# A transformer tower in one kernel: three routed parts of experts, an unrouted last unit, and at most three indirect transfers under way

## What was changed

The kernel is laid out anew.

- Products are plain float32 on 64 rows, the two batches of a unit on the two row halves of the array, with no high and low parts. Mixing takes both batches (128 x 1024) in one VectorE instruction.
- h stays transposed (channels on partitions) through the first two layers; the mean is taken off by a matmul with a centring matrix; sigmoids come from tanh, biases are added in the VectorE products.
- Units 0, 1 and 2 are each a routed part: 24 groups, 16 blocks of an expert each of their own (weights known ahead) and 16 shared blocks per part whose weights are loaded by their owner's number. 48 scatters and 48 gathers. Rows in DRAM are 64 wide, not 128.
- The last unit isn't routed: all 16 experts run on all its tokens (32 dense items of 256 tokens x 2 batches), with the inputs of w2 scaled by the token's weight for the expert, and the sum held in PSUM.
- GpSimd waits before each indirect transfer until the third one before it has landed.
- Routed items begin at beat 66, beside the last unit's state-space part; dense items come behind them, and the combining of routed parts among them.

```diff
-PART_UNITS = ((0, 1), (2,), (3,))
+PART_UNITS = ((0,), (1,), (2,))
...
-FFN_BEAT = 76
-FFN_RATE = 2
+FFN_BEAT = 66
+
+FFN_RATES = (2, 2, 0, 1, 2, 2, 5, 4, 3, 4, 1, 4, 3, 2, 4, 4, 2, 4, 3, 4, 4, 4, 6, 1)
+POOL_ORDER = ("s0", "s1", "s2", "g0", "g1", "g2")
+PIECES = 4
+WEIGHT_BUFS = 8
+RES_BUFS = 4
+
+UNDER_WAY = 3
+GIVEN_LOADS = 4
...
+AHEAD = (0, 0, 0, 0, 0, 0, 0, 0)
+EARLY = sum(GROUPS[:-1])
...
+COMBINE_AFTER = (31, 35, 39, 47, 49, 53)
...
+            def scatter(u):
+                pool.wait_ge(zeroed, 16 * PARTS)
+                pool.wait_ge(norm_done[1], u + 1)
+                pool.wait_ge(slot_done, u + 1)
+                for i in range(UT):
                     for k in range(2):
+                        n = 2 * i + k
+                        if n >= UNDER_WAY:
+                            pool.wait_ge(scattered[u][n % UNDER_WAY], 16 * (n // UNDER_WAY))
                         pool.indirect_dma_start(
+                            out=slots_dram[PART_OF[u]], out_offset=bass.IndirectOffsetOnAxis(ap=slot_i[:, u, k, i:i + 1], axis=0),
+                            in_=n2[:, u % 2, i, :], in_offset=None).then_inc(scattered[u][n % UNDER_WAY], 16)
+
+            def gather(u):
+                r = PART_OF[u]
+                for i in range(RES_BUFS):
+                    pool.wait_ge(stored[i], 16 * (sum(GROUPS[:r + 1]) // RES_BUFS))
+                for i in range(UT):
                     for k in range(2):
+                        m, n = divmod(2 * i + k, 2 * LAST_TILES)
+                        landed = gathered[u * COMBINES + m]
+                        if n >= UNDER_WAY:
+                            pool.wait_ge(landed[n % UNDER_WAY], 16 * (n // UNDER_WAY))
+                        elif m >= 1:
+                            ahead = 2 * LAST_TILES + n - UNDER_WAY
+                            pool.wait_ge(gathered[u * COMBINES + m - 1][ahead % UNDER_WAY], 16 * (ahead // UNDER_WAY + 1))
                         pool.indirect_dma_start(
+                            out=back_v[:, u, i, k, :], out_offset=None, in_=results_dram[r],
+                            in_offset=bass.IndirectOffsetOnAxis(ap=slot_i[:, u, k, i:i + 1], axis=0)
+                        ).then_inc(landed[n % UNDER_WAY], 16)
+
+            for name in POOL_ORDER:
+                if name[0] == "s":
+                    scale_rows(int(name[1]))
+                    scatter(int(name[1]))
+                else:
+                    gather(int(name[1]))
 
...
             def norm_squares(which, u):
+                s.wait_ge(cen_done[which], u + 1)
+                if which == 0 and u >= 1:
+                    s.wait_ge(var_done[1], u)
+                if which == 1:
+                    s.wait_ge(var_done[0], u + 1)
+                bank = (turn[:, :], side[:, 1, :])[which]
+                if u == LAST:
+                    s.activation(squares[:, :, :].rearrange("p i d -> p (i d)"), bank, ACT.Square).then_inc(squared[which], 1)
+                    return
+                for i in range(UT):
+                    last = s.activation(squares[:, i, :], bank[:, i * D:(i + 1) * D], ACT.Square, accum_out=stats[:, which, 0, i:i + 1])
+                last.then_inc(var_done[which], 1)
+
+            def take_raw(u):
+                if u >= 2:
+                    wait_landed(s, scattered[u - 2], 2 * UT)
+                s.activation(n2[:, u % 2].rearrange("p i d -> p (i d)"), side[:, 1, :], ACT.Copy).then_inc(raw_taken, 1)
 
...
+            def scores(step):
+                u, j = divmod(step, STEPS)
+                hh, th = unit_of(u)
+                if step == 0:
+                    pe.wait_ge(kq_done, 2)
+                if step == 4:
+                    pe.wait_ge(kq_done, 3)
+                if step == STEPS:
+                    pe.wait_ge(kq_done, 4)
+                if step == 2 * STEPS:
+                    pe.wait_ge(kq_done, 8)
+                if step >= 2:
+                    pe.wait_ge(mixed_done, step - 1)
+                for b in range(BH):
+                    mm = pe.matmul(ring[:, 2 * (step % 2) + b, :], kq[rows_b(b), hh, 0, j * P:(j + 1) * P],
+                                   kq[rows_b(b), hh, 1, th * CW:(th + 1) * CW], start=True, stop=True)
+                mm.then_inc(scores_done, 1)
+
+            def pv(step):
+                u, j = divmod(step, STEPS)
+                pe.wait_ge(mixed_done, step + 1)
+                if step == 0:
+                    pe.wait_ge(v_done, 2)
+                if step == 2 * STEPS:
+                    pe.wait_ge(v_done, 4)
+                if j == 0 and u >= 1:
+                    pe.wait_ge(relu_done, 2 * u)
+                for b in range(BH):
+                    mm = pe.matmul(acc[rows_b(b), :], v[:, u // 2, j, b, :], mixed[:, step % MIX_BUFS, b, :],
+                                   start=j == 0, stop=j == JT - 1)
+                mm.then_inc(pv_done, 1)
+
...
+            def product(col, done):
+                for b in range(BH):
+                    mm = pe.matmul(side[:, b, :], wssm_sb[rows_b(b), col:col + CH], nT[rows_b(b), :], start=True, stop=True)
+                mm.then_inc(done, 1)
+
+            def product_d(u):
+                pe.wait_ge(nT_done, u + 1)
+                if u == 0:
+                    pe.wait_ge(ld_small, 64)
+                    pe.wait_ge(kq_done, 8)
+                    pe.wait_ge(gate_w_done, 1)
+                else:
+                    pe.wait_ge(logits_done, u)
+                    pe.wait_ge(h_done, u)
+                product(D0, d_done)
+
...
+            def turn_h(u):
+                pe.wait_ge(raw_taken, u + 1)
+                pe.wait_ge(var_done[1], u + 1)
+                for t in range(TT):
+                    mm = pe.transpose(side[:, 1, t * P:(t + 1) * P], hT[:, u % 2, t * P:(t + 1) * P], ident[:, :])
+                mm.then_inc(h2_done, 1)
+
+            def count(u):
+
+
+                pe.wait_ge(chosen_done, u + 1)
+                pe.wait_ge(nT_done, u + 2)
+                if u == ROUTED_UNITS - 1:
+                    counted[0] = 1
+                    if n_results[0] > 0:
+                        pe.wait_ge(res_read, n_results[0])
+                picked = chosen[:, :, :].rearrange("p i e -> p (i e)")
+                n = UT * NE
+                pe.matmul(turn[:, 0:n + NE], before[:, :], picked, start=True, stop=False)
+                for i in range(1, UT + 1):
+                    mm = pe.matmul(turn[:, i * NE:n + NE], ones[:, :], picked[:, 0:n + NE - i * NE], start=False, stop=i == UT)
+                mm.then_inc(count_done, 1)
+
+            def owner_rows(u):
+                r = PART_OF[u]
+                pe.wait_ge(spread_done, r + 1)
+                if r == PARTS - 1:
+                    counted[0] = 2
+                    if n_results[0] > 0:
+                        pe.wait_ge(res_read, n_results[0])
+                pe.matmul(turn[0:1, 256:256 + SHARED[r]], owner_col[0:SHARED[r], :], ident[0:SHARED[r], 0:SHARED[r]],
+                          start=True, stop=True).then_inc(owner_row, 1)
+
...
+            def hidden(p, q):
+
+                n = ITEMS[p][1]
+                r, g = part_and_group(n)
+                k = SHARED_NO.get(n)
+                if n == 0 and q == 0:
+                    pe.wait_ge(ld_w12, 32)
+                    pe.wait_ge(mixed_done, ALL_STEPS)
+                if g >= OWN_GROUPS and q == 0:
+                    if g == OWN_GROUPS:
+                        pe.wait_ge(owner_done, r + 1)
+                    _, owner[n] = nc.values_load_multi_w_load_instructions(
+                        owner_i[0:1, k * GB:(k + 1) * GB], engines=[PE_ENGINE], min_val=0, max_val=NE - 1,
+                        skip_runtime_bounds_check_because="the owner of a block is at most NE - 1")
+                    pe.wait_ge(ld_shared[k % WEIGHT_BUFS], 16 * GB * (k // WEIGHT_BUFS + 1))
                 pe.wait_ge(sin_done, n + 1)
+                if p >= 2:
+                    pe.wait_ge(act_done, p - 1)
+                for part in range(2):
+                    c = (part * PAIRS + q) * P
+                    for b in range(2):
+                        if g < OWN_GROUPS:
+                            w = w12_sb[rows_b(b), own_expert(g * GB + 2 * q + b)]
+                        else:
+                            w = w12_shared[rows_b(b), k % WEIGHT_BUFS, q]
+                        mm = pe.matmul(hidden_banks(p)[:, b, c:c + P], w[:, part * HID:(part + 1) * HID],
+                                       slots_t[rows_b(b), n % 2, q, :], start=True, stop=True)
+                if q == PAIRS - 1:
+                    mm.then_inc(hid_done, 1)
+
+            def result(p):
+                n = ITEMS[p][1]
+                r, g = part_and_group(n)
                 if n == 0:
                     pe.wait_ge(ld_w3, 16)
+                    pe.wait_ge(nT_done, UNITS)
                 else:
                     pe.wait_ge(res_read, n)
+
+                if counted[0] > n_seen[0]:
```

(156 more changed lines are left out.)

1582 lines of the change are left out of this document (746 added, 836 removed).

## The program it belongs to

```python
q, k, v = x @ Wq + bq, x @ Wk + bk, x @ Wv + bv
retained = einsum('bts,bsd->btd', d_gamma * einsum('btd,bsd->bts', q, k), v)
y = retained @ Wo + bo
h = where(y >= 0, y, prelu_a * y)

n = layernorm(h)
x_proj, delta = n @ Wx + bx, n @ Wd + bd
Bm, C = split(n @ Wbc + bbc, 2)
A_bar = exp(-softplus(delta))
s = scan(s * A_bar + (1 - A_bar) * Bm * x_proj)      # along T, 128 states
h = h + (C * s) @ Wy + by

n = layernorm(h)
top_probs, top_idx = top_k(softmax(n @ gate_w + gate_b), 2)   # then scaled to sum 1
hidden = silu(n @ w1[e]) * (n @ w2[e])                        # 16 experts, 64 -> 128
h = h + sum over e of dispatch[e] * (hidden @ w3[e])          # 128 -> 64
```

## Baseline

| | |
|---|---|
| median of 3 runs | 342.03 us (341.43 to 342.69) |
| span of the profiled execution | 342.1 us |
| PE busy | 240.3 us (70%), 1384 matmuls |
| DVE busy | 201.6 us (59%) |
| ACT busy | 137.5 us (40%) |
| POOL busy | 151.5 us (44%) |
| PE busy, 30 to 60, 60 to 90, 90 to 120 us | 27.7, 26.0, 25.9 us |
| PE busy, 150 to 170 and 170 to 190 us | 9.2 and 10.6 us, granted clock 0.51 and 0.67 |
| PE busy, 230 to 250 and 250 to 270 us | 20.0 and 20.0 us, granted clock 1.00 |
| PE busy, 300 to 342 us | 0.0 us |
| first turn of a loaded group of tokens (chain of waits) | 185.2 us |

### One profiled run, no edit

How to read it: one execution, slowest core, us unless ns; L and a number is a source line. 1 busy time by engine, 2 the same in 40 slices (tenths; PEclk the granted TensorE clock), 3 DMA queues, 4 the chain that set the end, 5 groups by cost and what they waited for, 6 DMA issues and landing times.

```text
span 342.1 us, 4572 instructions
## 1 busy us (share of the span) xinstructions
PE 240.3 (70%) x1384; PEld 179.0 (52%) x1384; DVE 201.6 (59%) x390; ACT 137.5 (40%) x226; POOL 151.5 (44%) x157
## 2 busy tenths in 40 slices
PE   8979997986998669754362779499999999100000
PEld 8947533544554516333232768499999998100000
DVE  1595877578578889978895546833333333551011
ACT  4261424723771325513570763255555555100000
POOL 2031002302140100777787750277037777777770
PEclk9899999998999567975585856789999999655555
DMA  7999970000000000113515512256556643431210
GB/s 183 311 289 384 385 235 0 2 0 1 0 2 0 1 0 0 48 47 111 166 46 172 161 53 55 80 145 189 148 133 161 161 97 74 82 80 39 42 41 20
DMA packets 49654, 35.47 MB, mean 104 GB/s; under 512 B 22688, under 2 KB 44256, under 8 KB 49632
## 3 DMA queue, kind: packets, MB, share of 16 engines
q1 hardware_dynamic: 30752, 25.21, 24.7%
q0 software_dynamic: 4096, 6.30, 7.0%
q10 hardware_dynamic: 14784, 3.67, 4.8%
HBM read 18.91 MB, written 16.25 MB: 103 GB/s over the span
## 4 chain that ended last, share of the span: by engine, by line
PE 40%; POOL 20%; DVE 17%; issue 14%; ACT 3%; DMA 3%; POOLq 0%; DVEq 0%
POOL x_raw L484 17%; PE ring L704 6%; PE acc L715 6%; PE ring L841 4%; PE bank L743 3%; PE acc L863 3%; PE ring L805 3%; PE bank L670 2%; PE ring L824 2%; PE bank L686 2%; PE bank L671 2%; PE bank L766 2%; DVE mixed L957 2%; PE ring L852 2%; PE ring L786 1%
## 5 line engine op out<-in xcount | busy, mean ns | idle before, releaser
L471 POOL DMA_INDIRECT slots<-ffn_rows,slot_i x64 | 67.3, 1052 | 58.1 <-DVE slot_i L1087 39.5
L484 POOL DMA_INDIRECT x_raw<-results,slot_i x64 | 61.6, 962 | 32.9 <-issue 32.9
L957 DVE TENSOR_TENSOR mixed<-ring,dg 128x512 f32<-128x512 f32 x64 | 42.4, 683 | 15.4 <-PE acc L715 12.7
L704 PE MATMUL ring<-qk 128*128 128x512 f32 x128 | 45.1, 445 | 4.9 <-DVE mixed L957 3.0
L1113 DVE TENSOR_TENSOR dg<-ring,dg 128x512 f32<-128x512 f32 x28 | 19.4, 691 | 42.0 <-ACT dg L604 41.8
L841 PE MATMUL ring<-qk 128*128 x224 | 38.8, 319 | 7.1 <-DVE dg L1113 7.1
L841 PEld LDWEIGHTS ring<-qk 128*128 128x128 f32 x224 | 32.9, 203 | 10.5 <-issue 7.7
L715 PE MATMUL acc<-mixed,v 128*64 128x512 f32 x128 | 36.3, 647 | 0.0
L704 PEld LDWEIGHTS ring<-qk 128*128 128x128 f32 x128 | 22.8, 202 | 24.7 <-DVE mixed L957 10.3
L863 PE MATMUL acc<-dg 128*128 x224 | 30.7, 284 | 1.1 <-DVE dg L1119 1.1
L863 PEld LDWEIGHTS acc<-dg 128*128 128x128 f32 x224 | 29.8, 207 | 1.3 <-issue 1.2
(11 more groups left out here) (156 smaller groups left out, 413.2 us busy)
## 6 DMA issues: line engine op xcount, KB each, us to landing
dg<-slots SPq DMA_DIRECT2D x28, 256.0 KB, 3.3
dg<-dgT SPq DMA_DIRECT2D x8, 512.0 KB, 11.6
slots<-zeros SPq DMA_DIRECT2D x8, 512.0 KB, 7.4
results<-dg ACTq DMA_DIRECT2D x28, 128.0 KB
slots<-zeros SPq DMA_DIRECT2D x4, 768.0 KB, 13.0
x_raw<-xT SPq DMA_DIRECT2D x8, 256.0 KB, 7.0
x_raw<-w SPq DMA_DIRECT2D x8, 256.0 KB, 5.2
slots<-ffn_rows,slot_i POOLq DMA_INDIRECT x64, 2.3
```

The costliest lines, as they stand in the source:

```text
L471: pool.indirect_dma_start(out=slots_dram[r], out_offset=bass.IndirectOffsetOnAxis(ap=slot_i[:, hh, i, k:k + 1], axis=0), in_=ffn_rows[:, h ...
L484: pool.indirect_dma_start(out=back_v[:, hh, i, k, :], out_offset=None, in_=results_dram[r], in_offset=bass.IndirectOffsetOnAxis(ap=slot_i[ ...
L704: mm = pe.matmul(ring[:, m % RING, :], qk[:, hh, 1 + part, b * T + j * P:b * T + (j + 1) * P], qk[:, hh, 0, b * T + th * CW:b * T + (th + ...
L957: dve.tensor_tensor(mixed[:, m // BH % 2, b, :], ring[:, m % RING, :], dg[:, u % 2, j, :], ALU.mult).then_inc(mixed_done, 1)
```

## Measured

New time over old: 0.8147, so faster.

The changed kernel takes 279.75 us (median of 4 runs, 276.42 to 283.24) against 341.73 us of the kernel before on the same chip (median of 4 runs, 340.43 to 342.69). The ratio is 0.8147, with a 95% interval of 0.8084 to 0.8211. Ratios leave out every run that took over 1.5% longer than its kernel's fastest, and medians don't, so the two can differ by a per cent or so. The profiled execution took 279.41 us, with a span of 277.7 us.

The account below looks back on a forecast made before the run. The prediction took TensorE's work to bound the kernel: 247 us of it, about 8 us of stalls between engines and 4 us for the last turn and store gave 259 us, range 234 to 285 us.

Parts of the forecast that it names:

- the gathers: End of kernel, TensorE idle for the last 42 us: 48 gathers instead of 64, covered by 32 dense items, remove this tail.
- the placement: Between 150 and 187 us: most of the wait for placing tokens goes, as two parts are placed during mixing.
- pairs on 64-row halves run side by side: TensorE's float32 products: a pair of 512-column products on two 64-row halves takes 1.01 us, as on two column halves.
- The forecast's way to a slower kernel, 363 us: TensorE's pairs run one after the other, adding 32, 16, 24 and 32 us; chance of slower 0.03.
- The cap of three: GpSimd's indirect transfers: costs little, since a landing of 2.4 us is shorter than three issues, 3.75 us.
- 247 us of work for TensorE: Whole kernel: start 13, projections 12, attention 65, state-space part 42, routed items 67 and dense items 48 us.
- A routed item: Expert stage on TensorE: turning 0.3, hidden 1.5, result 1.0, so 2.8 us each; 24 are 67 us.
- The start to the first scores: Beginning of the kernel, up to the first attention scores: 13 us.
- Dense items: Last unit's experts on TensorE, 256 columns: 1.0 us for hidden and 0.5 for the result; 32 are 48 us.
- projections, attention and state-space part: TensorE before the experts: projections 12 us, attention 32 steps at 2.02 = 65, state-space part four units at 10.5 = 42.
- stalls between engines, about 8 us: Added to TensorE's work: about 8 us of stalls while VectorE, 27 us a unit, is as loaded as TensorE.

## Review

### Why the time fell by 18%, and why it fell less than forecast

The kernel went from 341.7 to 279.75 us, where 259 us were forecast, with a range of 234 to 285 us and a chance of 0.96 for faster. The direction was right, and so were the two sources of the gain that could be tested, the gathers and the placement. The sum missed by 20.7 us, because it took TensorE for busy and at full clock in the expert stage. It would have missed by more if its terms for TensorE's work hadn't been too large.

**Main cause of the gain: GpSimd's gathers are no longer behind everything.** Before, TensorE's last result came at 293.1 us and the end at 342.1 us (49 us behind it, where the forecast read 42), and 32 of the 64 gathers filled the time between, one per 1.25 us. After, 48 gathers ran from 163.5 to 247.5 us beside the experts, and the end came 4.0 us behind the last result: 45.0 us less. With all 48 gathers, and the combining that needs them, put behind the last dense item and nothing else changed, the kernel took 345.3 us, 65.6 us more. That is more than the 45 us, since 16 more gathers than before come behind everything, and at 1.25 us each they are 20 us. Part of what makes this possible is that the last unit isn't routed: its 32 dense items give TensorE 59 us of work (214.7 to 273.7 us) that needs neither scatter nor gather. That part was only read from the trace; a kernel with a routed last unit wasn't tried.

**Second cause: placement is mostly off the path.** TensorE turned the first group of tokens 36.1 us after mixing had ended before, and 3.0 us after it now, since unit 0 is placed and scattered during mixing and unit 1 placed before it ends. The forecast named this. With only the scatters of unit 0 held back until unit 1 was placed too, the first group came 13.4 us later and the kernel took 16.6 us more. The rest of the 33.1 us was only read from the traces.

**The claim that pairs on 64-row halves run side by side held.** The forecast took 1.01 us for a pair of 512-column products; it measured 1.06 us for scores and state-space products. One single product of 512 columns in plain float32, on all 128 rows, took 1.06 us too (at 27.75 us, right between two pairs of scores), so the second product of a pair costs nothing. The Trainium skill's page TensorEngine Tiling (Array Packing), section Key Properties, says that different tiles can load weights and multiply in parallel; the trace agrees (1.06 us for the pair, 1.06 us for the single product). The forecast's way to a slower kernel, 363 us, needed that to fail.

**Start and mixing gave 32.7 us that no run took apart.** The first mixed tile came at 12.7 us and not at 22.6, and mixing shortened from 126.5 to 103.7 us. TensorE was busy for 107.7 us of mixing before and for 95.6 us after, and idle for 18.8 and 8.1 us. Which of the fused VectorE products, the wider mixing and the lighter TensorE work did this wasn't separated.

**The cap of three was rightly called cheap.** GpSimd waited 2.7 us in all for an earlier transfer to land. Without the cap the kernel took 281.67 us, ratio 0.8202 (0.8121 to 0.8282) against 0.8147 (0.8084 to 0.8211), no difference that can be told. Its profiled execution had a further stretch of half clock, some 14 us from 154 us on; whether that has to do with the cap isn't known, and a difference of a few microseconds would be hidden by such stretches.

**Terms that were too large.** The forecast summed 247 us of work for TensorE. It was busy for 245.7 us up to its last result, but about 40 us of these ran at half clock; at full clock the work would have been about 226 us, 21 us less than forecast. A routed item at full clock takes 2.35 us, not 2.8 (its hidden products 1.09 us, not 1.5), so 24 take 56 us and not 67. The start to the first scores took 10.0 us, not 13. Dense items were right, 1.47 us against 1.5. The other 7 us are spread over projections, attention and state-space part.

**The step that failed: "stalls between engines, about 8 us", and no term for the clock.** TensorE was idle for 28.0 us up to its last result, not 8, and the half clock added about 20 us to its work. The sum as measured is 226 + 20 + 28 + 4 (tail) = 278 us, the span being 277.7 us. That the time still fell within the forecast's range is in part luck: 21 us too much work stood against 40 us too little for stalls and clock. The half clock was to be seen in the trace before (0.51 from 150 to 170 us). Two holes, 12.1 us of idle time, and the half clock behind them, about 18.5 us, cost about 31 us together:

- First hole, 167.2 to 172.9 us. SyncE issues its transfers in order, and 16 loads of expert weights at addresses read from a table took it 12.3 us. The stores of finished results and the first token loads of part 2 stood behind them, ScalarE waited 5.5 us for a store to free a buffer, and TensorE ran dry for 5.7 us. With the weight loads issued between the token loads this hole shrank to 0.8 and 1.6 us, but a new one of 3.4 us came 10 us later, and the gain in time isn't certain: two of four runs took 270.7 and 273.7 us, the other two 280.5 and 280.7 us.
- Second hole, 199.8 to 206.3 us. A load of tokens issued at 190.2 us took 16.05 us, where the median load takes 2.8 us. ScalarE spread 4 MB of dispatch weights over 64 rows for the dense items from 181 to 194 us, more than half of it issued ahead of this load. With that spread cut to 16 of 512 columns, the loads landed within 2.9 us and three of four runs took 264.2 to 267.7 us. The gathers aren't the reason: with none under way a load at the same place still took 14.1 us. The Trainium skill's page DMA: Bandwidth & Descriptors, section Issuing engines are not separate DMA queues, says that transfers of ScalarE, SyncE and GpSimd run on the same 16 DMA engines and interleave. The trace agrees: ScalarE's transfers held up SyncE's load, 16.05 us with the full spread and at most 2.9 us with the small one.
- Behind each hole TensorE worked for 17.5 and 19.6 us at half clock, where a routed item took 4.34 us for 2.35. That is about 18.5 us more than at full clock, on top of 12.1 us of idle time: the clock cost more than the holes.

With both causes taken away (the small spread, and part 2's shared weights not loaded), the four runs took 252.9 to 260.3 us, all below every run with the small spread alone. In the profiled one, 252.9 us, the mean granted clock was 0.993, and TensorE was idle for about 18 us up to its last result. So about 16 us of idle time have nothing to do with the two holes, twice the forecast's 8 us; half of them, 8.1 us, lie in mixing.

That the half clock doesn't come with the transfers is shown by the run with the small spread alone: half clock at a DMA share of 0.33 behind the hole that stayed, and full clock where the hole was gone. What brings it is open in part. It came behind every hole of 3.7 us or more that these runs have in the expert stage, but also behind waits of 0.8 and 1.6 us with the weight loads issued between, and behind waits of 0.4 and 0.6 us in the run without the cap, while waits of 0.8 and 1.4 us with both causes gone, and the same 0.4 and 0.6 us in the changed kernel, left the clock at 1.00.

### What to carry to other kernels

Work that one slow engine does in a row at the end (here 48 gathers, 60 us) is hidden by keeping back TensorE work that doesn't need it. Look along each in-order issue queue for cheap but many issues in front of something urgent, and for large transfers issued just ahead of small loads on the path. When summing TensorE's work, charge a hole of 6 us with the slow clock behind it too: here each such hole cost about 15 us. Expect the clock to fall sometimes behind short waits as well, and runs of one kernel to spread: the shortest and the longest of the changed kernel, 276.4 and 283.2 us, had mean granted clocks of 0.938 and 0.897.

### What the runs showed of the hardware that was not expected

- In the holes of 5.7 and 6.4 us TensorE's granted clock fell to 0.50. It stayed there for 17.5 and 19.6 us of TensorE's work, 30 matmuls per 5 us instead of 60.
- Short waits had no fixed outcome. Behind waits of 0.4 and 0.6 us, with TensorE busy for 4.04 of the same 5 us, the clock stayed at 1.00 in the changed kernel and fell to 0.50 for some 14 us in the kernel without the cap.
- A single float32 product of 512 columns on 128 rows and a pair of them on two 64-row halves took the same 1.06 us.
- A 128 KB load issued in the middle of 4 MB of spreading transfers of another engine took 16.05 us, against 2.8 us in the median.
- SyncE needed 12.28 us to issue 16 loads of 64 KB at addresses from a table, 0.77 us each; a store with a fixed address took 0.36 us of issue.
- 48 gathers beside TensorE's experts did not slow them visibly: the last dense result came at the same time with them, 273.7 us, and without them, just before 273.9 us (one profiled execution each).
